# One graph layer on one core: the low part of the biases in the same product as the high part, W_Q's low part placed later, W2 products two tiles ahead

### What is the reference?

```
xn = layernorm(x)
agg = segment_sum(xn[src], dst)
x = x + relu((xn + agg) @ W1 + b1) @ W2 + b2
Q, K = elu(xn @ Wq.T) + 1, elu(xn @ Wk.T) + 1           # 8 heads
x = x + Q @ (K.T @ V) / (Q @ K.sum())
z = layernorm(layernorm(x)) * ln_scale + ln_bias
out_shared = swiglu(z @ shared_in_w.T) @ shared_out_w.T + shared_out_b
group = argmax(z @ group_gate_w.T + group_bias)           # 2 groups of 4 experts
topv, topi = top_2(softmax(expert logits of the group))   # topv normalised to sum 1
cnt[row, expert] = 1 for the two chosen; comb[row, expert] = topv
h = swiglu(z @ expert_in_w.T)                             # the same for all experts
routed = cnt @ expert_out_bias + sum_e comb[:, e] * (h @ expert_out_weight[e].T)
x = x + out_shared + routed
```

### What was edited?

The biases' high part now lies in rows 0 to 8 of one operand and the low part in rows 32 to 40, with zeros elsewhere. The counts are laid out twice over 41 columns (`chosen2`, with a column of ones behind each set) and transposed into a 128-row `cntT`, so that a tile's output product begins with one product instead of two. Two small loads bring the biases a second time. W_Q's low part is written by VectorE behind the one-hot operands of the second edge pair of tile 4 instead of ahead of them. In the loop of the second norm the W2 product of a tile is issued two tiles ahead, between the first input product and the transposes, and no longer one tile ahead in front of the gates.

```diff
@@ -40,6 +40,7 @@
 COLS = [(0, 417), (417, 417), (834, 416)]
 VW = 130
 UNIT = 2048
+LOW_AT = 32
 MAX_TILES = (2 * N_NODES + EXPERTS * 127) // 128
 JW = 32
 
@@ -118,7 +119,7 @@
         r = slots(0, 4)
         z1 = r.put("z1", [P, 2, D], F32)
         vbuf = r.put("vbuf", [P, 2, KB, VW], F32)
-        bias_in = r.put("bias_in", [EXPERTS + 1, D], F32)
+        bias_in = r.put("bias_in", [LOW_AT + EXPERTS + 1, D], F32)
         b1 = r.put("b1", [128, KB], F32)
         lnp = r.put("lnp", [128, 2, KB], F32)
         srci = r.put("srci", [EC, CHUNKS], I32)
@@ -170,7 +171,7 @@
         ft = r.put("ft", [128, 2, KB, P], F32)
         identf = r.put("identf", [128, 128], F32)
         r = region(*spare)
-        cntT = r.put("cntT", [EXPERTS + 1, N_NODES], F16)
+        cntT = r.put("cntT", [128, N_NODES], F16)
         mask16 = r.put("mask16", [P, T, EXPERTS], F16)
         before = r.put("before", [P, T + 1, EXPERTS], F16)
         oh8 = r.put("oh8", [P, 2, T, EXPERTS], F32)
@@ -192,6 +193,7 @@
         r = slots(13)
         sil_s = r.put("sil_s", [128, 2, 417], F32)
         h32_s = r.put("h32_s", [128, 2, 417], F32)
+        chosen2 = r.put("chosen2", [P, T, LOW_AT + EXPERTS + 1], F16)
         acc = slots(13).put("acc", [P, 2, D], F32)
         hsh = slots(8, 3).put("hsh", [128, HB, N_NODES], F16)
         hsl = again(r_g).put("hsl", [128, HB, N_NODES], F16)
@@ -216,7 +218,7 @@
         den = small.put("den", [P, 2, 2, HEADS], F32)
         node_id = small.put("node_id", [P, T], F32)
         tlo = small.put("tlo", [NT, 2], F32)
-        bias9 = small.put("bias9", [EXPERTS + 1, 2, D], F16)
+        bias9 = small.put("bias9", [128, D], F16)
         eidt = small.put("eidt", [1, JW], I32)
         gidx = small.put("gidx", [128, JW], U32)
         sidx = small.put("sidx", [128, JW], U32)
@@ -237,7 +239,7 @@
         b2_in, hid_out, acc_out, pad_out = sem("b2_in"), sem("hid_out"), sem("acc_out"), sem("pad_out")
         const_ok, const2_ok = sem("const_ok"), sem("const2_ok")
         w_hi, w_lo = sem("w_hi"), sem("w_lo")
-        bias_hi, bias_lo, par_ok = sem("bias_hi"), sem("bias_lo"), sem("par_ok")
+        bias_zero, bias_hi, bias_lo, par_ok = sem("bias_zero"), sem("bias_hi"), sem("bias_lo"), sem("par_ok")
         dve_c = sem("dve_c")
         edges_f, diag_ok, rows_ps, range_ok, tab_ps, tab_ok = (
             sem("edges_f"), sem("diag_ok"), sem("rows_ps"), sem("range_ok"), sem("tab_ps"), sem("tab_ok"))
@@ -276,7 +278,7 @@
         sel_ok, sel_exp, identf_ok = sem("sel_ok"), sem("sel_exp"), sem("identf_ok")
         idx2_ok, added = sem("idx2_ok"), [sem("added0"), sem("added1")]
 
-        n_small = 7 * 16
+        n_small = 9 * 16
         block = ctx.enter_context(nc.Block())
 
         def tiles(eng, step, peeled=1):
@@ -326,6 +328,8 @@
             sp.dma_start(gb[:, :], d["gate_b"].broadcast_to((P, GATES))).then_inc(small_in, 16)
             sp.dma_start(bias_in[0:EXPERTS, :], d["expert_b"]).then_inc(small_in, 16)
             sp.dma_start(bias_in[EXPERTS:EXPERTS + 1, :], d["shared_b"]).then_inc(small_in, 16)
+            sp.dma_start(bias_in[LOW_AT:LOW_AT + EXPERTS, :], d["expert_b"]).then_inc(small_in, 16)
+            sp.dma_start(bias_in[LOW_AT + EXPERTS:LOW_AT + EXPERTS + 1, :], d["shared_b"]).then_inc(small_in, 16)
             sp.wait_ge(w_lo, 1)
             sp.dma_start(stage[:, 0, :], d["weights"][2]).then_inc(stage_in, 16)
             with sp.Fori(3, N_UNITS) as u:
@@ -370,6 +374,7 @@
                 pool.tensor_tensor(r1[:, 2, lo:hi], r1[:, 0, lo:hi], r1[:, 1, lo:hi], ALU.pow).then_inc(root_ok, 1)
 
             pool.memset(r1[:, 1, :], -0.5).then_inc(part_ok, 1)
+            pool.memset(bias9[:, :], 0.0).then_inc(bias_zero, 1)
             pool.wait_ge(part_ok, 1)
             roots(0, 0, 2)
             roots(1, 2, 5)
@@ -616,7 +621,10 @@
                     adjacency(p)
                 if t == EARLY:
                     act.wait_ge(small_in, n_small)
-                    act.activation(bias9[:, 0, :], bias_in[:, :], ACT.Copy, scale=S_W).then_inc(bias_hi, 1)
+                    act.wait_ge(bias_zero, 1)
+                    for at in (0, LOW_AT):
+                        rows = slice(at, at + EXPERTS + 1)
+                        act.activation(bias9[rows, :], bias_in[rows, :], ACT.Copy, scale=S_W).then_inc(bias_hi, 1)
                     act.activation(b1s[:, :], b1[:, :], ACT.Copy, scale=S_G).then_inc(par_ok, 1)
                     act.activation(lns[:, :, :], lnp[:, :, :], ACT.Copy, scale=S_F).then_inc(par_ok, 1)
             queries(11)
@@ -740,8 +748,8 @@
                 if n == 20:
                     act.wait_ge(cnt_ps, 1)
                     for g, count in ((0, 8), (1, 2)):
-                        act.activation(cntT[0:EXPERTS, g * 8 * P:(g * 8 + count) * P].rearrange("p (t c) -> p t c", c=P),
-                                       ps16[0:EXPERTS, 6 + g, 0:count * 128].rearrange("p (t c) -> p t c", c=128)[:, :, 0:P],
+                        act.activation(cntT[0:LOW_AT + EXPERTS + 1, g * 8 * P:(g * 8 + count) * P].rearrange("p (t c) -> p t c", c=P),
+                                       ps16[0:LOW_AT + EXPERTS + 1, 6 + g, 0:count * 128].rearrange("p (t c) -> p t c", c=128)[:, :, 0:P],
                                        ACT.Copy, scale=S_H).then_inc(cnt_ok, 1)
 
             act.wait_ge(pad_ok, 1)
@@ -1005,14 +1013,14 @@
                 if t < T - 1:
                     low(t + 1)
                 keys(t - 1)
-                if t == EARLY:
-                    split_lo(*first_units[2])
                 if t - 1 in Q_MID:
                     queries(Q_MID[t - 1])
                 if t - 1 in Q_END:
                     queries(Q_END[t - 1])
                 for p in pair[1:]:
                     edges(p)
+                    if p == pair[1] and t == EARLY:
+                        split_lo(*first_units[2])
             keys(T - 1)
             queries(9)
             queries(10)
@@ -1053,8 +1061,9 @@
             tiles(dve, attend)
             split_lo(*first_units[3])
             split_lo(*first_units[4])
-            dve.wait_ge(bias_hi, 1)
-            dve.scalar_tensor_tensor(out=bias9[:, 1, :], in0=bias_in[:, :], scalar=S_W, in1=bias9[:, 0, :],
+            dve.wait_ge(bias_hi, 2)
+            rows = slice(LOW_AT, LOW_AT + EXPERTS + 1)
+            dve.scalar_tensor_tensor(out=bias9[rows, :], in0=bias_in[rows, :], scalar=S_W, in1=bias9[rows, :],
                                      op0=ALU.mult, op1=ALU.subtract).then_inc(bias_lo, 1)
 
             for m in range(KB):
@@ -1107,13 +1116,15 @@
             def norm2(i):
                 for b in range(2):
                     t = 2 * i + b
-                    if later(i, b):
+                    if later(i, b, 2):
                         second_sum(t, b)
                     if later(i, b):
                         logits(t - 1)
                     if later(i, b, 2):
                         dve.wait_ge(zt_ps, t - 1)
                     normalise(t, b, x_sb[:, t, :], z2[:, b, :], 1.0)
+                    if not later(i, b):
+                        second_sum(1, 1)
                     if isinstance(i, int) and 1 <= t < 4:
                         split_lo(*late_units[t - 1])
                     if later(i, b):
@@ -1191,6 +1202,15 @@
                     link(ins)
                 link(dve.tensor_tensor(mask16[:, :, :], oh8[:, 0, :, :], oh8[:, 1, :, :], ALU.add))
 
+            def choices_twice():
+
+                dve.wait_ge(hid_out, 16 * T)
+                link(dve.memset(chosen2[:, :, :], 0.0))
+                for at in (0, LOW_AT):
+                    dve.tensor_copy(chosen2[:, :, at:at + EXPERTS], mask16[:, :, :])
+                    ins = dve.memset(chosen2[:, :, at + EXPERTS:at + EXPERTS + 1], 1.0)
+                link(ins)
+
             def count_choices():
 
                 link(dve.memset(before[:, 0, :], 0.0))
@@ -1200,7 +1220,7 @@
 
             def thresholds():
 
-                dve.memset(cntT[:, :], S_H)
+                dve.memset(cntT[:, :], 0.0)
                 link(dve.tensor_scalar(thr[:, :], iop[0:P, 0:JW + 1], 128.0, None, ALU.mult))
                 dve.nop().then_inc(const2_ok, 1)
 
@@ -1314,6 +1334,7 @@
             low_unit(1)
             sin_steps(7, 8)
             thresholds()
+            choices_twice()
             sin_steps(8, 9)
             place_choices()
             sin_steps(9, 10)
@@ -1595,6 +1616,8 @@
 
             pe.wait_ge(g_act, 10)
             second_product(1, 1)
+            pe.wait_ge(x1_done, 1)
+            second_product(2, 0)
             pe.wait_ge(identf_ok, 1)
 
             def turn2(t, b, reused):
@@ -1629,19 +1652,19 @@
             def norm2(i):
                 for b in range(2):
                     t = 2 * i + b
-                    if later(i, b, 2) and not (isinstance(i, int) and t == T - 1):
-                        pe.wait_ge(x1_done, t)
-                        second_product(t + 1, 1 - b)
                     if later(i, b):
```

(12 more changed lines are left out.)

### Where does the old version spend its time?

How to read it: one execution, slowest core, us unless ns; L and a number is a source line. 1 busy time by engine, 2 the same in 40 slices (tenths; PEclk the granted TensorE clock), 3 DMA queues, 4 the chain that set the end, 5 groups by cost and what they waited for, 6 DMA issues and landing times.

```text
span 705.8 us, 12231 instructions
## 1 busy us (share of the span) xinstructions
PE 683.6 (97%) x3971; PEld 412.7 (58%) x3972; DVE 312.3 (44%) x695; ACT 295.3 (42%) x431; POOL 198.7 (28%) x217
## 2 busy tenths in 40 slices
PE   9989999999999999999999999999998989999995
PEld 4656777675555666666655555555554444555552
DVE  5888777558465543433306775321114332111110
ACT  5665654423276564545615433420005443222220
POOL 3300000049300111111212342340005655445442
PEclk9999999999999999999999999999999999999998
DMA  8510000004443132001110322234115986566653
GB/s 250 151 61 1 1 1 1 1 15 136 164 126 113 60 117 91 29 29 40 48 59 1 120 100 79 88 113 142 57 44 173 275 221 137 122 132 132 134 104 45
DMA packets 17742, 65.57 MB, mean 93 GB/s; under 512 B 2345, under 2 KB 2685, under 8 KB 13737
## 3 DMA queue, kind: packets, MB, share of 16 engines
q1 hardware_dynamic: 6911, 35.38, 15.5%
q0 software_dynamic: 7776, 21.24, 14.0%
q10 hardware_dynamic: 3018, 8.46, 3.7%
HBM read 49.79 MB, written 15.28 MB: 92 GB/s over the span
## 4 chain that ended last, share of the span: by engine, by line
PE 79%; DMA 8%; ACT 3%; DVE 3%; issue 3%; POOL 1%; POOLq 0%; ACTq 0%; DVEq 0%; SPq 0%
PE ps L1392 61%; PE ps L1566 6%; DMA stage<-weights 6%; PE ps L1495 4%; PE ps L1710 2%; PE ps L1549 1%; DMA out<-acc 1%; PE ps L1427 1%; PE ps L1614 1%; ACT wslots L503 1%; DMA got<-hid,gcur 1%; DVE wslots L814 1%; PE ps L1726 1%; PE ps L1605 1%; DMA x_sb<-x 0%
## 5 line engine op out<-in xcount | busy, mean ns | idle before, releaser
L1392 PE MATMUL ps<-wslots,heT 128*128 x648 | 144.2, 379 | 1.6 <-issue 0.9
L1392 PE MATMUL ps<-wslots,fT 128*125 128x512 f16 x480 | 107.1, 380 | 0.3 <-DVE fT L1122 0.2
L1392 PEld LDWEIGHTS ps<-wslots,heT 128*128 128x128 f16 x648 | 62.9, 98 | 72.2 <-issue 2.6
L1392 PE MATMUL ps<-fT,wslots 128*128 128x417 f16 (+1 forms) x576 | 102.4, 340 | 0.0
L814 DVE SCALAR_TENSOR_TENSOR wslots<-stage,wslots 128x2048 f16<-128x2048 f32 (+1 forms) x30 | 70.3, 2345 | 43.7 <-ACT wslots L503 43.7
L1392 PEld LDWEIGHTS ps<-wslots,fT 128*125 128x125 f16 (+1 forms) x480 | 64.4, 136 | 35.6 <-DVE fT L1122 0.5
L1392 PEld LDWEIGHTS ps<-fT,wslots 128*128 128x128 f16 x576 | 55.9, 97 | 45.4
L424 POOL TENSOR_TENSOR he<-h,he 125x512 f16<-125x512 f32 x20 | 23.1, 1155 | 158.3 <-ACT he L691 158.3
L503 ACT ACTIVATE wslots<-stage 128x2048 f16<-128x2048 f32 (+1 forms) x30 | 57.0, 1905 | 22.9 <-DMA stage<-weights 20.4
L469 POOL DMA_INDIRECT out<-y,scur x27 | 48.0, 1778 | 62.2 <-ACT y L784 41.6
L1360 DVE COPY heT<-ps 128x1024 f16<-128x1024 f16 x27 | 18.6, 689 | 95.4 <-PE ps L1710 95.4
(11 more groups left out here) (240 smaller groups left out, 870.2 us busy)
## 6 DMA issues: line engine op xcount, KB each, us to landing
stage<-weights SPq DMA_DIRECT2D x31, 1024.0 KB, 5.0
hid<-he ACTq DMA_DIRECT2D x10, 500.0 KB
out<-acc ACTq DMA_DIRECT2D x10, 250.0 KB
x_sb<-x SPq DMA_DIRECT2D x1, 1120.0 KB
x_sb<-x SPq DMA_DIRECT2D x1, 672.0 KB
out<-pad ACTq DMA_DIRECT2D x2, 256.0 KB, 2.2
x_sb<-x SPq DMA_DIRECT2D x1, 448.0 KB
got<-hid,gcur POOLq DMA_INDIRECT x27, 5.0
```

The source lines that it names most:

```text
L1392: ins = pe.matmul(out_ap, left(lh, k), right(rh, k), start=start and k + lh + rh == 0, stop=stop and k == blocks - 1 and lh == 1)
```

### How long did it take before?

| | before |
|---|---|
| median of 3 runs | 709.08 us (706.51 to 709.19) |
| the profiled execution's own time | 707.57 us |
| its span, granted TensorE clock (mean) | 705.8 us, 0.993 |
| TensorE busy | 683.6 us (97%) |
| VectorE / ScalarE / GpSimd busy | 312.3 / 295.3 / 198.7 us |
| chain that ended last | TensorE 79%, DMA 8%, ScalarE 3%, VectorE 3%, issue 3% |

### What happened to the run time?

Run time went down by 1.2%.

| | before | after |
|---|---|---|
| median | 707.8 us (702.88 to 709.19, 4 runs) | 698.54 us (697.71 to 699.24, 4 runs) |
| profiled execution's own time, span | 707.57, 705.8 us | 699.24, 697.5 us |
| TensorE busy | 683.6 us (97%) | 678.6 us (97%) |
| VectorE / ScalarE / GpSimd busy | 312.3 / 295.3 / 198.7 us | 311.9 / 295.8 / 201.3 us |

The ratio is 0.9884 with a 95% interval of 0.9852 to 0.9916, which is 8.2 us less (5.9 to 10.5): faster beyond the spread, and by less than 2%. The two medians alone differ by 9.3 us, the two spans by 8.3 us.

The account below looks back on a forecast made before the run. TensorE was taken to bound the kernel, busy 683.6 of 705.8 us. Terms of 3.8 + 1.5 + 1.0 = 6.3 us, with 0.2 us given back, gave 703.0 us, range 700.5 to 707.5 us.

Parts of the forecast that it names:

- W_Q's low part: Second edge pair: written behind it, saves TensorE's 2.1 us key wait and 0.9 + 0.8 us of slow products, 3.8 us.
- the slow stretch: Eight and twelve products behind the key wait, 0.9 and 0.8 us too long; gone if tied to the wait.
- The bias products: Output stage: ten fewer products at 0.22 us give 2.2 us, 1.5 us if the first three are lost.
- The loss at the first store: Output stage: first three tiles' saving may be lost, as TensorE waits for the first store, 8.66 us after its start.
- W2 two tiles ahead: Second norm's tile loop: fills the 1.0 us wait for the first normalised tile; 0.2 us given back at loop end.
- The strongest way to the other side: Tile loop: columns 1.2 us late in nine tiles, 10.8 us against 6.3 us gained, 713.6 us; chance of slower 0.05.

### Why the gain was larger than predicted

**The main cause.** The kernel is bound by TensorE, and the change took 8.3 us from it: waits, slow products, ten dropped products, and idle time in front of weight loads (707.57 to 699.24 us in the two profiled executions). The largest part is W_Q's low part, 3.8 us; then the bias products, 3.2 us; then the W2 product two tiles ahead, 1.2 us. Each was tested by a kernel of its own. The prediction had 6.1 us: 3.8, 1.5 and 0.8 us. So the gain was larger by 1.7 us in the bias products and by 0.4 us in the W2 product.

**W_Q's low part: right.** The prediction gave 3.8 us, 2.1 us for the wait for the one-hot keys and 1.7 us for the products behind it, if the slow stretch went with the wait. It did. One of its terms came out right by a slip: it gave the twelve slow products as 0.8 us too long, but its own two numbers, 3.55 us and 2.66 us, are 0.89 us apart, and the second is a distance in the chain and the first a duration. Held against the duration after the change, 2.78 us, they were 0.77 us too long. In the kernel before, the 2 us ahead of 47 us have no busy TensorE, and the granted clock of the 4 us behind is 0.57:

```profile
45.00:47.00 2.00, 0.00 (x0) 0.00 (x0) 2.00 (x10) 2.00 (x3) 0.00 (x0) 1.00 0.51 102
47.00:51.00 4.00, 3.97 (x15) 2.49 (x16) 4.00 (x16) 1.23 (x2) 0.00 (x0) 0.57 0.51 213
```

A mean of 0.57 of full speed is mostly the lower of the two levels, 1.2 GHz. With the W_Q step put back, the next edge pair started 3.86 us later, and the clock fell to 0.57 again; with nine useless products in the place of the wait the clock stayed at 1.00 and 1.6 us were saved there, although the keys came no sooner. The Trainium skill, "TensorE: Matmul & The Clock Gate", Part 1, says that the gate follows how busy the engine has been recently; these two runs agree.

**The bias products: the step that failed.** The prediction took the cost of one of the two bias products as that of any product, 5.32 us / 24 = 0.22 us, in each of ten tiles, lost the first three to the wait for the first store, and came to 1.5 us. Measured, a tile went from 5.90 to 5.39 us, 0.51 us each; the part was worth 3.2 us. The two bias products contracted over 9 rows between products over 128 rows. At such a place the weight loads (PEld) of the kernel before show this:

```profile
489.77 0.19 PEld L1726 LDWEIGHTS ps<-bias,cntT 9*125 x2 [0.39 <-issue]
490.34 0.19 PEld L1392 LDWEIGHTS ps<-wslots,hsh 128*125 x2 [0.39 <-issue]
```

The weight load waits at each change of the row count, into the 9 rows and out of them. The change also pads both operands with zeros to 128 rows, and that ended both waits. With the single product cut to 41 rows, all else as changed, a tile took 5.68 us: 0.29 us of the 0.51 us are the change of rows. With the 128-row product issued twice a tile took 5.61 us: the other 0.22 us are the product. So the row count, which the prediction did not look at, was worth more than the product that was dropped. The figure could be had ahead, from the chain before. In the output stage it has

```profile
484.51 5.32 PE ps L1392 x24
489.84 0.57 PE ps L1726 x2
490.41 5.32 PE ps L1392 x24
```

and in the routed rows, for 24 products of the same 512 columns without a bias product among them,

```profile
601.76 5.18 PE ps L1392 x24
```

The step of 5.90 us, less 25 products at 5.18 / 24 us, leaves 0.50 us. The Trainium skill, "TensorEngine Tiling (Array Packing)", Key Properties, states that "Changing tiling mode (not just tile) drains the TensorE"; the idle loads agree with such a drain, while no record here names the mode.

**The loss at the first store: right in kind.** The prediction said that what the first three tiles save is lost, since TensorE then waits for the first tile's store. The wait grew from 0.2 to 1.8 us, which is three tiles' 1.5 us. Seven tiles at 0.51 us make 3.6 us; 3.2 us arrived. The first store took 8.85 us against 8.66 us before, which took 0.2 us back, and the first tile behind the wait gained 0.2 us ahead of its 24 products where the others gained 0.36 us. The longer store need not be an effect of the change: in five kernels made from the changed one it took 8.39 to 8.48 us.

**W2 two tiles ahead: right, and a little small.** The prediction gave 1.0 us for the filled wait and took 0.2 us back at the end of the loop. Measured 1.2 us: 1.00 us of wait and 0.19 us because the four transposes behind it took 0.43 us instead of 0.62 us in the chain. With the old order put back, all else as changed, the wait of 1.00 us was there again and the stretch up to the shared expert's input stage took 1.20 us longer. Nothing was given back: TensorE idled 0.15 us ahead of the first input product of the tile before last in both orders. The strongest way to the other side, columns that come 1.2 us late in each of nine tiles, did not come: a tile of the loop took 14.20 us before and after. No row of the kernel before had shown those 1.2 us.

**The base: why the time fell out of the range.** The predicted 703.0 us was counted from 709.08 us, a median of three. The kernel before took 702.88 to 709.88 us in 24 executions, with a median of 707.7 us, and its profiled one took 707.57 us. With the right terms the sum would have been 709.08 - 8.3 = 700.8 us, which is still inside the predicted 700.5 to 707.5 us, and from 707.7 us it would have been 699.4 us. Measured were 698.54 us. So of the 4.5 us by which the forecast was too high, 2.2 us are its terms, above all the biases, 1.4 us are the base, and 0.9 us are no more than the spread of the executions. None of the three alone would have taken 703.0 us below 700.5 us.

The stretch that moves between executions is the last stage, the routed rows, with its gathers and weight transfers. From the last output product to the last routed one it took 166.9 us before, 166.7 us after, and 163.6, 166.7, 167.0, 168.7 and 169.4 us in five further kernels in which it is the same as after. A range that goes by the spread of three times leaves this out. In the trace with 163.6 us TensorE waited 2.6 us for gathers in all; in those with 168.7 and 169.4 us it waited 4.8 and 5.3 us, and both have a second stretch of slow products, 24 in 7.04 us instead of 5.35 us, behind such a wait. The trace of the kernel before has waits of 5.6 us and no slow stretch. Which of the transfers makes the gathers late was not tried.

### What carries over to other kernels?

A product costs its place as well as its columns: read the step of a loop from the chain and subtract the other products, and do not divide a neighbour's time by its count, above all where the row count changes. Padding a short contraction to the rows of its neighbours, 0.29 us a tile here, can be worth more than the product that is dropped. A wait of TensorE is priced with the products behind it at the clock that they get, and a gain of a few us is read at stage borders, not at the end of a kernel whose last stage moves by up to 6 us on its own.

### What was not expected of the hardware?

A single change of row count in front of a product and one behind it cost 0.29 us together, although the loads themselves take the same time (0.13 us for 41 rows, 0.14 us for 128). The clock did not answer each idle time of about the same length alike. In the last stage of the changed kernel the 16 transposes behind a wait of 2.27 us took 1.76 us:

```profile
538.24 1.76 PE L1733 MATMUL ps<-ident,got 128*128 128x128 f16 x16 [2.27 <-DMA got<-hid,gcur]
```

while before the same 16 took 1.05 us behind a wait of 2.41 us:

```profile
546.51 1.05 PE L1710 MATMUL ps<-ident,got 128*128 128x128 f16 x16 [2.41 <-DMA got<-hid,gcur]
```

The 24 products behind took 6.33 us after and 5.35 us before. In the five further traces a wait of 2.49 to 2.62 us at this place was followed by slow products as well, also in the one whose last stage was the shortest. The wait for the first output store in the changed kernel, 1.83 us, left the granted clock at 1.00. So a wait of about this length mostly brought slow products behind it, some 1.7 us here, and once it did not; what decides it these traces do not show. It is a part of the spread of the last stage, beside the waits for the gathers themselves.
